# The routed last stage of a two-layer block, placed inside the attention stage's program block

## What was changed

The function `tiles` goes, and its work is written into the engine programs of `attention`, behind or inside the closing slots. The buffers are laid out again: the large attention buffers of stream 1 lie first, those of stream 0 behind them, and the last stage's tensors are laid over both. The sorted rows of six batches and the weights lie over stream 0's buffers, and the two gather targets over stream 1's; batches 6 and 7 reuse the row buffers of 0 and 1. The block weights, copied by VectorE before, and the block biases, a one-hot matmul before, are now fetched by 80 small transfers on the SyncE queue, ahead of the row loads on that queue. VectorE adds the bias, GpSimd scales. ScalarE normalises 7 of the 10 rows and VectorE 3. PSUM now has two banks for transposes and two for results.

```diff
+            @block.sync
+            def _(sp):
+                regs = [sp.alloc_register(f"ti_block{j}") for j in range(TBLOCKS // 2)]
...
+                sp.wait_ge(out_ready, (TURNS - 1) * 2)
+                for half in two:
+                    sp.load(regs, k.block_at[0:1, half * len(regs):(half + 1) * len(regs)])
+                    for i, r in enumerate(regs):
...
+                        sp.dma_start(t_weights[:, j, :], flat_weights[:, bass.ds(at, D)]).then_inc(weights_loaded, 16)
+                        sp.dma_start(t_bias[q * TB:(q + 1) * TB, g, :], flat_bias[bass.ds(at, D)].partition_broadcast(TB)).then_inc(bias_loaded, 16)
...
+                sp.wait_ge(scattered[0], BY_POOL + FOUR * 16 * CPB)
+                sp.wait_ge(outcome_free, 2 * HALVES * PAIRS - 1)
+                load(0, first_loaded)
+                load(1, second_loaded)
+                load(2, next_loaded)
+                load(3, next_loaded)
...
+                def tiles_ahead():
+                    for n in two:
+                        tile_statistics(n, range(TROWS))
+                        tile_means(n)
+                        tile_shift(n)
+                    tile_normalise(0)
...
@@ VectorE's slot
                     if f:
                         dve.wait_ge(res_rstd, f.count * 2 + 1)
                         normalise(nc, lambda c: res[f.s][:, c, :], mv[f.s], rstd[f.s], hn[f.s]).then_inc(hn_ready, 1)
+                    if not a:
+                        tiles_ahead()
@@ ScalarE's slot
+                    if not a:
+                        tile_deviation(0)
                     if f:
                         for t in range(FT):
+                            if not a and t == 2:
+                                tile_normalise(0, 0)
                             act.wait_ge(hid_ready, f.count * FT + t + 1)
                             nc.scalar.activation(hidden[f.s][:, t, :], ...)
...
+                    if not a:
+                        tile_normalise(0, 1)
+                        tile_deviation(1)
                     if f:
                         res_deviation(f, 1)
@@ VectorE, a unit's result
+                    dve.wait_ge(y_ready, i + 1)
+                    nc.vector.tensor_tensor(rows[n][:, part, :], y_bank(i)[:, 0:size(part) * D].rearrange("p (r d) -> p r d", d=D),
+                                            t_bias[:, part, :], ALU.add).then_inc(y_biased, 1)
@@ GpSimd
+                def tiles():
+                    for i in range(FOUR * UNITS + 1):
+                        tile_scaled(i)
+                    for c in range(CPB):
+                        gather(0, c)
+                        tile_scaled(FOUR * UNITS + 1 + c)
+                    for i in range(FOUR * UNITS + 1 + CPB, NB * UNITS):
+                        tile_scaled(i)
+                    for c in range(CPB):
+                        gather(1, c)
@@ TensorE
+                def tile_products(i):
...
+                    if i > 1:
+                        pe.wait_ge(y_biased, i - 1)
+                    pe.wait_ge(t_hT_ready, i + 1)
...
+                def tiles():
+                    pe.wait_ge(weights_loaded, 16 * TBLOCKS)
+                    for i in range(NB * UNITS):
+                        tile_products(i)
+                        if i + 2 < NB * UNITS:
+                            tile_turned(i + 2)
@@ the function tiles, taken out
-                    for j, r in enumerate(range(part.start, part.stop)):
-                        mm(Y_bank(i)[:, j * D:(j + 1) * D], onehot[:, r * P:(r + 1) * P], k.tile_b[:], start=(j == 0), stop=False, skip_group_check=True)
```

More of the change, by code:

```diff
@@ L417, in load_weights @@
         (k.bf1[:], ins["L1_attn_bf1"].rearrange("l (t f) -> f (l t)", f=P).rearrange("f (l t) -> f l t", l=L)),
-        (k.tile_b[:], ins["L1_ffn_b"]),
     ]
@@ L1248, with attention @@
 ROUTE_STEPS = 2 + 3 + 1 + 1 + 5
-def attention(nc, k):
+def attention(nc, k, ins, out):
     with ExitStack() as ctx:
@@ L1264, in attention @@
         each = lambda name, shape: [m.sb(f"at_{name}{s}", shape) for s in two]
[L1265 to L1279, removed]
         stats = each("stats", [P, GC, 6])
@@ L1291, in attention @@
         gain_out, bias_out = k.ga1, m.sb("at_bias_out", [P, NB, D])
+        t_stats, t_mv, t_rstd, t_shift = ([m.sb(f"ti_{n}{i}", [P, TROWS] + w) for i in two]
+                                          for n, w in (("stats", [6]), ("mv", [2]), ("rstd", []), ("shift", [])))
+        WIDE, SUBS = [("xn", [GC, D]), ("xres", [GC, D]), ("xT", [G]), ("sqq", [G]), ("sqk", [G]), ("vT", [G]), ("kf", [G]), ("qf", [G]),
+                      ("kt", [GC, P]), ("v1", [GC, HQ, HQ, DV]), ("state", [GW * SLOT + 12]), ("qa", [NSUB, HQ, SUB])], [
+                          ("kb", [NSUB, HQ, SUB]), ("weights", [2, 2, 8, 2, SUB]), ("vb", [NSUB, HQ, HQ, DV])]
+        bytes_of = lambda shapes: 4 * sum(int(np.prod(w)) for _, w in shapes)
+        with ExitStack() as streams:
+            of = Mem(nc, streams)
+            second = {n: of.sb(f"at_{n}1", [P] + w) for n, w in WIDE + SUBS}
+            first = {n: of.sb(f"at_{n}0", [P] + w) for n, w in WIDE + SUBS}
+        xn, xres, xT, sqq, sqk, vT, kf, qf, kt, v1, state, qa, kb, weights, vb = ([first[n], second[n]] for n, _ in WIDE + SUBS)
+        state = [t[:, 0:GW * SLOT].rearrange("p (w j) -> p w j", j=SLOT) for t in state]
+        FOUR, HELD = NB // 2, 6
+        back = [m.sb(f"ti_back{i}", [P, CPB, FOUR, D]) for i in two]
+        m.sb("ti_behind_back", [P, (bytes_of(WIDE + SUBS) - 2 * 4 * CPB * FOUR * D) // 4])
+        held = [m.sb(f"ti_rows{n}", [P, TROWS, D]) for n in range(HELD)]
+        m.sb("ti_behind_rows", [P, (bytes_of(WIDE) - HELD * 4 * TROWS * D) // 4])
+        t_weights, t_bias = m.sb("ti_weights", [P, TBLOCKS, D]), m.sb("ti_bias", [P, TROWS, D])
+        rows = held + held[:NB - HELD]
+        t_hT = [t[:].rearrange("p b d -> p (b d)")[:, i * G:(i + 1) * G] for t in (k.ca1, k.sa1) for i in two]
+        tile_y = [nc.dram_tensor(f"tile_y{i}", [TROWS * P, FOUR * D], F32).ap() for i in two]
         tokens = lambda t: [t[s][:].rearrange("p (c d) -> p c d", d=D) for s in two]
@@ L1312, in attention @@
              "vk_taken", "hT_taken", "res_stats", "res_rstd"))
+        t_ = lambda name: m.sem("ti_" + name)
+        (weights_loaded, bias_loaded, t_stats_ready, t_rstd_ready, t_shift_ready, t_xn_act, t_xn_vec, t_xT_ready, t_hT_ready,
+         y_ready, y_biased, y_scaled, x_done) = (t_(n) for n in (
+             "weights_loaded", "bias_loaded", "stats_ready", "rstd_ready", "shift_ready", "xn_scalar", "xn_vector", "xT_ready", "hT_ready",
+             "y_ready", "y_biased", "y_scaled", "x_done"))
+        BY_QUEUE, BY_POOL = 16 * (TILES // TQ + 1), 16 * (TILES // TQ)
+        first_loaded, second_loaded, next_loaded, later_loaded = k.rows_by_queue[0:4]
+        y_stored = [k.rows_by_queue[4 + min(n, 2) + n // FOUR] for n in range(NB)]
+        scattered, gathered = [k.rows_by_pool[i] for i in (0, 0, 0, 0, 1, 1, 2, 3)], k.rows_by_pool[4:8]
         cols_scaled, wu_ready, wu_taken = (s_(n) for n in ("cols_scaled", "wu_ready", "wu_taken"))
@@ L1336, in attention @@
         BODY = LAYERS * HALVES
+        PARTS = (slice(0, 4), slice(4, 7), slice(7, TROWS))
+        UNITS = len(PARTS)
+        order = [s * PAIRED + g for g in range(PAIRED) for s in two]
+        size = lambda part: part.stop - part.start
+        unit = lambda i: divmod(i, UNITS)
+        t_bank, y_bank = lambda i: k.ps[i % 2], lambda i: k.ps[2 + i % 2]
+        x_four = lambda i, c: k.x[:].rearrange("p (s g c) d -> p g s c d", s=2, c=CPB)[:, 2 * i:2 * i + 2, :, c, :]
+        back_four = lambda i, c: back[i][:, c, :, :].rearrange("p (g s) d -> p g s d", s=2)
+        out_four = lambda i, c: out.rearrange("(s g) (c p) d -> p g s c d", s=2, p=P)[:, 2 * i:2 * i + 2, :, c, :]
         layer_at = lambda i, turn: Here(i % 2, i // 2 % L, i // LAYERS % HALVES, turn + i // BODY)
@@ L1364, in _, with tile_statistics @@
                 st = Steps(dve, vec_steps, VEC_STEPS)
+                loaded = [(first_loaded, 1), (second_loaded, 1), (next_loaded, 2), (next_loaded, 2), (later_loaded, 2), (later_loaded, 2),
+                          (later_loaded, 3), (later_loaded, 4)]
+                def tile_statistics(n, which):
+                    sem, count = loaded[n]
+                    dve.wait_ge(sem, BY_QUEUE + 16 * count)
+                    for r in which:
+                        nc.vector.bn_stats(t_stats[n % 2][:, r, :], rows[n][:, r, :])
@@ new lines, in tile_means, with tile_shift @@
+                def tile_means(n):
+                    nc.vector.drain()
+                    for r in range(TROWS):
+                        last = nc.vector.bn_aggr(t_mv[n % 2][:, r, :], t_stats[n % 2][:, r, :])
+                    last.then_inc(t_stats_ready, 1)
+                def tile_shift(n):
+                    dve.wait_ge(t_rstd_ready, n + 1)
```

(123 more changed lines are left out.)

143 lines of the change are left out of this document (27 added, 116 removed).

## The computation

```
h = _layernorm(x, axis=-1) * (1 + cb) + sb          # cb, sb: one row of 128 for each batch
x = x + gb * _L1_ffn_ref(h, L1_ffn_tile_sigs, L1_ffn_W, L1_ffn_b)

# _L1_ffn_ref, x is (8, 1024, 128), W is (8, 128, 128), b is (8, 128)
scores = jnp.einsum('sp,tp->st', pe, jnp.sign(tile_sigs))
idx = jnp.argmax(scores, axis=-1)
y_all = jnp.einsum('bsd,tod->bsto', x, W) + b
out = jnp.take_along_axis(y_all, idx4, axis=2)[:, :, 0]
```

## Baseline

| | |
|---|---|
| Median of 3 runs | 1930.59 us (1925.44 to 1938.57) |
| Profiled execution: own time, span | 1930.89 us, 1929.1 us |
| TensorE matmul busy over the span | 1621.0 us (84%) |
| VectorE, ScalarE, GpSimd busy | 1457.2, 934.8, 789.6 us |
| Stretch 1832 to 1850: PE busy, granted clock | 17.62 us of 18.00, 0.84 |
| Stretch 1850 to 1870: PE busy, granted clock | 20.00 us of 20.00, 1.00 |
| Stretch 1890 to 1910: PE busy, granted clock | 17.00 us of 20.00, 0.50 |
| Stretch 1802 to 1816: PE, VectorE and ScalarE busy | 0.00, 0.06, 0.00 us of 14.00 |

### Its profile

The page is one execution under the profiler, slowest core; times in us unless marked ns, Lnnn a source line. Parts: engine busy times, 40 slices in busy tenths (PEclk is TensorE's granted clock), DMA queues, the critical chain, the costliest instruction groups (busy, mean ns, idle before and its releaser), DMA issues. The chain is left out here.

```text
span 1929.1 us, 66870 instructions
## 1 busy us (share of the span) xinstructions
PE 1621.0 (84%) x28168; PEld 1189.3 (62%) x28169; DVE 1457.2 (76%) x3861; ACT 934.8 (48%) x1938; POOL 789.6 (41%) x820
## 2 busy tenths in 40 slices
PE   5776465199927999999999999999999999999295
PEld 4343254189925776777776676676677677676174
DVE  3788654369967888889888888888888888888352
ACT  2777455356613444444444445444444444444181
POOL 0577757679943224224323323323323422422223
PEclk7888655599967999999999999999999999999585
DMA  7710010122230000000000000000000000000346
GB/s 198 171 46 1 1 42 33 47 58 63 64 110 2 3 3 11 6 3 8 8 3 8 8 3 8 8 3 8 8 3 8 8 3 6 11 3 3 99 126 181
DMA packets 85816, 67.03 MB, mean 35 GB/s; under 512 B 22024, under 2 KB 77584, under 8 KB 84784
## 3 DMA queue, kind: packets, MB, share of 16 engines
q1 hardware_dynamic: 64912, 38.98, 7.6%
q0 software_dynamic: 7680, 17.38, 2.8%
q10 hardware_dynamic: 12960, 6.77, 1.3%
HBM read 38.90 MB, written 29.45 MB: 35 GB/s over the span
## 5 line engine op out<-in xcount | busy, mean ns | idle before, releaser
L1566 POOL TENSOR_TENSOR at_xres<-at_xn,attn_rows 128x512 f32<-128x512 f32 x32 | 40.9, 1279 | 403.5 <-DVE at_xn L388 403.5
L1673 PE MATMUL psum<-attn_w,at_qa 128*128 128x128 f32 x1536 | 197.2, 282 | 0.0
L1719 PE MATMUL psum<-at_vT,attn_w 128*128 128x512 f32 x384 | 180.1, 612 | 6.7 <-ACT at_vT L1520 6.7
L1673 PEld LDWEIGHTS psum<-attn_w,at_qa 128*128 128x128 f32 x1536 | 179.3, 192 | 5.8 <-issue 0.5
L1404 DVE TENSOR_SCALAR at_kb<-at_kf,const 128x512 f32<-128x512 f32 x192 | 173.7, 964 | 0.0
L1571 POOL TENSOR_TENSOR at_xn<-at_sqk,attn_rows 128x512 f32<-128x512 f32 x48 | 63.6, 1325 | 199.5 <-DVE at_sqk L388 199.5
L1410 DVE STREAM_TRANSPOSE at_vb<-at_vT 32x512 uint32<-32x512 uint32 x192 | 134.7, 702 | 1.9
L1532 ACT ACTIVATE at_qa<-psum,attn_bf 128x512 f32<-128x512 f32 x192 | 122.4, 679 | 12.6 <-PE psum L1719 8.6
L1492 ACT ACTIVATE at_qa<-at_qf,const 128x512 f32<-128x512 f32 x192 | 127.4, 712 | 1.6
L1426 DVE TENSOR_TENSOR at_weights<-psum,const 128x1024 f32<-128x1024 f32 x96 | 115.6, 1204 | 11.7 <-PE psum L1642 11.1
L1719 PEld LDWEIGHTS psum<-at_vT,attn_w 128*128 128x128 f32 x384 | 69.9, 192 | 82.0 <-issue 70.4
(11 more groups left out here) (323 smaller groups left out, 4071.1 us busy)
## 6 DMA issues: line engine op xcount, KB each, us to landing
ex_xs<-sorted_x SPq DMA_DIRECT2D x80, 65.0 KB
ti_rows<-tile_rows SPq DMA_DIRECT2D x8, 640.0 KB
x<-in_L_attn_x ACTq DMA_DIRECT2D x8, 512.0 KB, 8.5
tile_rows<-in_L_attn_x SPq DMA_DIRECT2D x8, 512.0 KB
ex_feats<-token_y SPq DMA_DIRECT2D x4, 1024.0 KB, 7.9
tile_y<-ti_rows SPq DMA_DIRECT2D x16, 192.0 KB
expert_w<-in_L_ffn_w SPq DMA_DIRECT2D x1, 2048.0 KB, 9.3
tile_y<-ti_rows SPq DMA_DIRECT2D x8, 256.0 KB
```

The source lines that it names most:

```text
L1673: last = mm(bank(f.s, 1)[:, c * D:(c + 1) * D], hidden[f.s][:, t, c * P:(c + 1) * P], k.w2[:, f.l, t, :], start=(t == 0 and c == 0), stop= ...
L1719: mm(bank(f.s, c), k.w1[:, f.l, c * P:(c + 1) * P], hT[f.s][:], start=True, stop=True).then_inc(hid_ready, 1)
```

## A guess before measuring

Bound by the path from attention's end to the first unit, then VectorE, ScalarE and PSUM waits: first product about 1821, units end near 1879, scaling 1, store to output 21.5, first half's output 2; sum 1903 us, range 1885 to 1922.

## Timing with the edit

New time over old: 0.9961, so close to no change.

| | before | after |
|---|---|---|
| Median (20 runs each) | 1931.27 us | 1924.66 us |
| Profiled execution: span | 1929.1 us | 1921.9 us |
| First result of the last stage begins | 1836.65 | 1833.89 |
| Last result begins | 1907.06 | 1896.18 |
| From there to the end | 22.0 us | 25.7 us |

The ratio of after to before is 0.9961, 95% interval 0.9948 to 0.9974: a real but small gain, 0.4%, where 1.4% was forecast. By the two profiles the 7.2 us are 2.8 at the start of the last stage, of which 1.6 stand already ahead of the closing slot (its VectorE normalisation begins at 1785.30 before and at 1783.73 after) and are none of the change's; 8.1 in the stage itself (70.4 us against 62.3 from first to last result); and 3.7 given back behind it.

What follows compares the result with a forecast made beforehand.

Steps and rivals of the forecast that it cites:

- a closing slot held up by late rows: Attention's closing slot: batch 0's rows land near 1805, holding it about 17 us, so it ends near 1820, not 1802.
- at 0.5 each, 80 take 40 us: SyncE queue: 80 weight and bias transfers from about 1755.7, with register loads, last until about 1800.
- The price of more than 1.1 us named for the slower side: SyncE queue: each transfer over 1.1 us, queue free only at 1845, time 1950 us; slower by over 1%, chance 0.06.
- the deviation of the first batch ahead of the hidden activations: ScalarE's program in attention's closing slot: this order holds the slot up by about 17 us.
- 7.2 us a batch: Last stage: with bias matmuls gone, VectorE, ScalarE and PSUM waits set the pace; 58 us for eight batches against 74.
- 1 us at the end: Behind the last units, ending near 1879: GpSimd's scaling adds 1 us.
- The two PSUM banks: Last stage: waits on them, with VectorE and ScalarE, bound the pace; 7.2 us a batch estimated for all together.
- The tail: Behind the last units: scaling 1 us; store, second gather and output 21.5 as before; first half's additions and output 2.
- the start: Last stage's first product: comes at about 1821 us, 13 us earlier than before.

## Afterwards

### Why the prediction was wrong

The forecast was 1903 us (1885 to 1922) and the kernel takes 1924.66. The direction was right, and so was the picture of a closing slot held up by late rows. Two sizes in the sum were not, and both erred the same way; behind the second lies a cost that the forecast did not see, GpSimd's scaling holding VectorE up.

**The main cause of the small gain: 80 small transfers ahead of the row loads on one queue.** The changed kernel fetches 40 weight blocks and 40 bias blocks by separate transfers on the SyncE queue and issues the row loads of the last stage behind them. The transfers take the queue from 1755.5 to 1811.6 us, VectorE waits 31.6 us for rows, and attention's closing work, which stands behind the last stage's first statistics in the in-order programs of VectorE and ScalarE, waits with it. So the first result of the last stage comes at 1833.9 where it was 1836.65, though barrier, onehot matmul and weight copies are gone. With only the first two row loads moved between the two halves of the transfers the kernel took 1906.3 us, and with the weights copied by VectorE again 1901.9 us, against 1924.7: 18 and 23 us. That both lie near the forecast 1903 is chance: in them VectorE's statistics on the rows began at 1792.7 and 1796.0, and the forecast had the rows land near 1805.

**The step that failed first: "at 0.5 each, 80 take 40 us".** The row it came from showed 0.44 us for one fixed transfer. In the changed kernel one of these transfers took 0.49 to 0.53 us, so the row was a fair guide to the transfer. What was missed is what stands between and among them: about 0.1 us between two, single ones of 0.9 to 1.9 us, and a gap of 1.6 us from 1784.2, where the second half's registers are loaded. The mean is 0.70 us and the sum 56.1, so the rows were issued 12 us later than forecast and the first product came at 1831.8, not at 1821. The price of more than 1.1 us named for the slower side was not reached.

**Right: attention's closing slot is held up by the order in ScalarE's program.** It was said that the deviation of the first batch ahead of the hidden activations would hold the slot. The activations began at 1819.8 in place of 1790.6, 29 us later where 17 were forecast; the difference is mostly the rows' lateness, as the statistics on them began at 1816.5 and not near 1805. With the last stage's first work taken out of the slot, attention's last normalisation came at 1796.9 us in place of 1831.1, and the first result of the last stage 8.4 us earlier, counted from the start of the closing slot.

**The second step that failed: 7.2 us a batch.** TensorE did lose its bias matmuls (68.7 us busy in the stage before, 44.8 after) and ceased to set the pace, as was said. But from the first product to the end of the last result it took 64.9 us (1831.8 to 1896.7), against 58 forecast; from first to last result it took 62.3, and 70.4 before. The missing cost is GpSimd's scaling, which the forecast put at 1 us at the end. It is new beside VectorE and holds VectorE's normalisations and shifts: three rows take 1.81 us beside it and 0.85 without, and the shift 0.93 and 0.17. With the scaling left out the stage was 5.8 us shorter from first to last result. TensorE's clock was higher in that run, but kernels with the scaling, at several clocks, differed by only 0.6 us over the four batches in which this one gained 3.0.

A second cost is shown only in part. ScalarE computes the deviation of batch n+2 ahead of the first modulation of batch n+1, and TensorE waited 16.6 us for ScalarE. With that one call moved those waits stayed (16.5 us), VectorE's waits for TensorE fell from 15.7 to 10.1 us, four middle batches took 31.3 us in place of 35.1, and the end of the stage gave 2.8 us back; in all the stage was 2.2 us shorter. The two PSUM banks, named in the forecast as one of the bounds, ended 0.7 us of the waits of TensorE's matmuls; no run changed their number.

The Trainium skill, "SBUF — State Buffer", section "SBUF: two separate sides", says that an operation of VectorE in a two-port mode, or with two SBUF inputs beside a GpSimd operation that reads SBUF, and the GpSimd operation exclude each other for a whole instruction, and that "the other fully blocks". By that rule the shift, with two SBUF inputs, would be held and additions from PSUM would not; the trace agrees, with 0.93 in place of 0.17 us for the shift, and with 0.69 us for the addition of the results either way. The normalisation would be held if it runs in a two-port mode, which no run here shows; that it is held, the 1.81 us show.

**The tail was about right.** 24.5 us were forecast from the end of the last result (21.5 as before, 1 for the scaling, 2 for the first half's output moved there), and 25.2 were measured.

In sum, of 22 us between forecast and measurement the start brought 11 (first product at 1831.8 for 1821), the pace 7 (64.9 for 58) and the tail 1; the other 3 lie between the profiled execution's span (1921.9), in whose terms the sum was made, and the median.

### What to carry to other kernels

Removing a barrier gains only what the last-arriving input allows: before two stages are joined, list what must pass through each queue ahead of the first load, and count the issue of every small transfer with its gaps, not its own duration. In programs that run in order, work put ahead for a later stage turns a late load into a stall of the earlier stage; put it there only when its input is sure to be present. And work moved from one engine to another is priced beside its neighbours: the scaling was free on GpSimd by its own busy time, and cost on VectorE. A wait that ends at one engine can return at another when an order is changed, so judge by the distance between batches and by the end of the stage, not by one engine's waits.

### What the runs showed of the hardware

- A transfer with an address from a register cost the SyncE queue 0.49 to 0.53 us whether it moved 64 KB (128 partitions) or 16 KB (32 partitions), and 0.63 us with the gap behind it. Over 80 of them single long ones of 0.9 to 1.9 us raised the mean to 0.70.
- A shift of 128x10 elements with both inputs in SBUF took 0.17 us alone and 0.93 us beside a GpSimd multiplication of 1.0 us; the normalisation of three rows of 128x128 took 0.85 us alone and 1.81 us beside one of 1.3 us; statistics of five rows took 1.05 us either way.
- TensorE, idle for 27.5 us in the held slot, came back at the lower level: sixteen matmuls of the feed-forward took 3.79 us at 1821.1, granted 0.50, where the same shape and count took 2.05 us at 1768.0, in the slot before, at 1.00. The clock had fallen before the long stall (0.55 from 1786.8 to 1793.7, behind a wait of 3.9 us), as it had in the kernel before (0.59), where it was back at 1.00 for the feed-forward from 1794.4. So the stall cost up to 1.7 us more on these sixteen. Over the last stage the mean granted clock was the same before and after (0.74 and 0.73), so the clock does not explain the difference between the two kernels.
